# Seven iterations in the body of the engines' loop, nine turns in place of 63

## The diff under test

The body of the hardware loop holds the slots of seven iterations in a row, and the loop makes 9 turns. The iteration's number is formed from the counter of the turns.

```diff
 TURN = 6
+TURNS = 7
...
             for s in range(FIRST, TURN):
                 slot(0, s)
-            with eng.Fori(0, ITERATIONS - 1) as it:
-                for s in range(TURN, TURN + UNITS):
-                    slot(it, s)
+            with eng.Fori(0, (ITERATIONS - 1) // TURNS) as trip:
+                for r in range(TURNS):
+                    for s in range(TURN, TURN + UNITS):
+                        slot(trip * TURNS + r, s)
             for s in range(TURN, TURN + UNITS):
                 slot(ITERATIONS - 1, s)
```

## What the kernel has to compute

```python
emb = emb_tables[jnp.arange(26), sparse_idx]          # (B, 26, 64)
att = emb
for l in range(3):
    q, k, v = (split_heads(att @ w[l]) for w in (Wq, Wk, Wv))
    attn = softmax(einsum('hbik,hbjk->hbij', q, k))
    att = relu(merge(einsum('hbij,hbjd->hbid', attn, v)) + att @ Wres[l])
dnn_in = concat([X[:, 26:], emb.reshape(B, -1)])      # 13 + 26 * 64
h = relu(relu(dnn_in @ dnn_W1 + b1) @ dnn_W2 + b2)    # 256, then 128
logit = relu(X @ lin_W + lin_b) + concat([att.reshape(B, -1), h]) @ out_W
return sigmoid(logit)
```

## The kernel as it stood

| | before |
|---|---|
| median of 3 runs | 8444.18 us (8441.5 to 8449.73) |
| profiled execution, its own time | 8431.77 us |
| its span in the trace | 8429.9 us |
| mean granted TensorE clock | 0.97 |
| PE (TensorE matmul) busy | 8090.8 us, 96% |
| DVE (VectorE) busy | 5670.8 us, 67% |
| ACT (ScalarE) busy | 5815.7 us, 69% |
| POOL (GpSimd) busy | 4357.9 us, 52% |
| chain that ended last | PE 94%, issue 3%, POOL 2% |
| queue q8, kind instruction | 1212 packets, 19.86 MB, 1.0% |

### One profiled run, no edit

The page is one execution under the profiler, slowest core; times in us unless marked ns, Lnnn a source line. Parts: engine busy times, 40 slices in busy tenths (PEclk is TensorE's granted clock), DMA queues, the critical chain, the costliest instruction groups (busy, mean ns, idle before and its releaser), DMA issues.

```text
span 8429.9 us, 339120 instructions
## 1 busy us (share of the span) xinstructions
PE 8090.8 (96%) x135808; PEld 5583.3 (66%) x135808; DVE 5670.8 (67%) x10961; ACT 5815.7 (69%) x11649; POOL 4357.9 (52%) x5449
## 2 busy tenths in 40 slices
PE   7999999999999999999999999999999999999999
PEld 4666666666666666666666666666666666666666
DVE  5666666666666666666666666666666666666666
ACT  5676676676666766676666676676666766767666
POOL 7554555545555555455554455555545555455550
PEclk9999999999999999999999999999999999999999
DMA  3222222222222222222222222222222222222222
GB/s 77 61 65 62 63 67 62 65 65 62 66 63 63 66 62 66 64 63 66 62 65 64 62 67 62 63 66 62 66 64 62 66 63 65 64 62 67 61 63 52
DMA packets 411009, 538.89 MB, mean 64 GB/s; under 512 B 155241, under 2 KB 159798, under 8 KB 409654
## 3 DMA queue, kind: packets, MB, share of 16 engines
q1 hardware_dynamic: 303286, 409.64, 17.8%
q0 software_dynamic: 106496, 109.26, 7.4%
HBM read 115.58 MB, written 0.07 MB: 14 GB/s over the span
## 4 chain that ended last, share of the span: by engine, by line
PE 94%; issue 3%; POOL 2%; ACT 0%; DMA 0%; POOLq 0%; DVE 0%; SPq 0%
PE v_ps L352 20%; PE s_ps L431 15%; PE q_ps L339 15%; PE o_ps L443 13%; PE o_ps L362 13%; PE d_ps L381 8%; PE f_ps L405 3%; PE t_ps L315 3%; POOL rows L291 2%; PE d_ps L384 1%; PE f_ps L396 1%; PE k_ps L341 1%; POOL x_dnn L272 0%; PE f_ps L416 0%; ACT x L502 0%
## 5 line engine op out<-in xcount | busy, mean ns | idle before, releaser
L291 POOL DMA_INDIRECT rows<-in_table,idx_now x3328 | 3166.6, 951 | 3309.6 <-PE t_ps L315 2393.8
L573 DVE TENSOR_REDUCE row_max<-s_ps 128x16 f32<-128x416 f32 x1536 | 908.1, 591 | 2453.5 <-PE s_ps L431 2404.2
L471 ACT ACTIVATE k_bd<-k_ps 32x416 f32<-32x416 f32 x4608 | 2341.8, 508 | 53.6
L352 PEld LDWEIGHTS v_ps<-w_att,x 128*128 128x128 f32 x12288 | 1542.3, 196 | 1113.1 <-issue 1113.1
L352 PE MATMUL v_ps<-w_att,x 128*128 128x128 f32 x12288 | 1859.5, 295 | 59.0 <-issue 59.0
L339 PE MATMUL q_ps<-x,w_qk 64*64 64x416 f32 x6144 | 1461.2, 549 | 210.5 <-issue 210.2
L272 POOL COPY x_dnn<-x 64x208 f32<-64x208 f32 x2048 | 1171.7, 572 | 613.3 <-POOL x_dnn L272 397.2
L431 PEld LDWEIGHTS s_ps<-k_bd,q_sb 128*32 128x32 f32 x49152 | 1103.9, 110 | 547.7 <-issue 526.5
L431 PE MATMUL s_ps<-k_bd,q_sb 128*32 128x104 f32 x49152 | 1462.9, 258 | 0.0
L341 PE MATMUL k_ps<-x,w_qk 64*64 64x416 f32 x6144 | 1461.5, 549 | 0.0
L443 PE MATMUL o_ps<-pt_bd,v_sb 128*32 128x104 f32 x49152 | 1406.3, 253 | 0.0
(11 more groups left out here) (50 smaller groups left out, 5131.7 us busy)
## 6 DMA issues: line engine op xcount, KB each, us to landing
pt_bd<-pt_sb SPq DMA_DIRECT2D x6144, 64.0 KB
rows<-in_table,idx_now POOLq DMA_INDIRECT x3328
x_all<-in_xt SPq DMA_DIRECT2D x64, 39.0 KB
idx_all<-in_idx SPq DMA_DIRECT2D x1, 1664.0 KB, 7.4
w_emb<-in_w SPq DMA_DIRECT2D x2, 832.0 KB
out<-result SPq DMA_DIRECT2D x64, 1.0 KB
w_sb<-in_w SPq DMA_DIRECT2D x1, 128.0 KB
w_qk<-in_wq SPq DMA_DIRECT2D x2, 48.0 KB, 6.3
```

The source lines that it names most:

```text
L291: pool.indirect_dma_start(out=rows[:, g, halves[e]], out_offset=None, in_=table, in_offset=bass.IndirectOffsetOnAxis(ap=idx_now[:, at:at + ...
L352: last = pe.matmul(v_ps[:, g * PE_ROWS:(g + 1) * PE_ROWS], src[:, 4 * g:4 * g + 4, :], w_att[:, l, 0, :], start=True, stop=True)
L471: last = act.activation(to, keys, ACT.Copy)
```

## A guess before measuring

The prediction took TensorE to bound the kernel, busy for 8,090.8 of 8,429.9 us. Taking away 54 edges of 7.2 us saves 389 us, less a few us for surfacing waits: about 8,060 us, range 8,015 to 8,125.

## Timing with the edit

The kernel now needs 4.4% less time.

The kernel with seven iterations in the body takes 8072.12 us (median of four runs; 8071.09 to 8074.23) against 8446.95 us before (median of four, the three above and one more). The ratio is 0.9557, with a 95% interval of 0.954 to 0.9573: 374.8 us less, or 6.94 us for each of the 54 turns that are gone. The prediction was 8,060 us in a range of 8,015 to 8,125.

A forecast was written before the change was run, and what follows sets the result against it.

The forecast's parts named there:

- The gaps sit at the loop's edge and are TensorE's own: TensorE's "issue" gaps ahead of q_ps (210.2 us) and v_ps (59.0 us) are its jump back, about 4.3 us a turn.
- the instructions have to arrive anew: At the loop's edge TensorE jumps back and must get its instructions again; given as the reason for both "issue" gaps.
- Idling and clock: At the loop's edge, part of the cost is TensorE idling, part a clock near 1.2 GHz after it; no split given.
- The price of an edge, 7.2 us: Mean of two loop edges on TensorE, 7.8 and 6.6 us; times 54 turns taken away, 389 us go.
- The other engines have room: DVE and ACT are busy 67% and 69%, POOL 52%; a turn only 5% shorter leaves them room.
- a few us: Amount taken back from the 389 us gain for waits on other engines that surface.
- The way to the other side, register arithmetic: Wait values from trip x 7 + r overrun TensorE's sequencer: 0.3 us in 1,536 slots, 460 us added; slower 0.03.

## Review

### Why the prediction was right, and what it missed

**The gaps sit at the loop's edge and are TensorE's own: right.** The prediction read TensorE's idle time ahead of q_ps and v_ps, 269 us, as the price of jumping back at the end of each turn. With the seven-iteration body given to TensorE alone the kernel took 8072.95 us, with all four engines 8072.12 us, and with the three others alone 8427.19 us against 8427.81 us before. The main cause of the 374.8 us is therefore that TensorE jumps back over its long body 8 times in place of 62.

**Why a jump costs that.** Each of the 62 jumps held TensorE in its branch, 3.61 us in the median. A 16 KB instruction transfer fell inside every one of them, and the branch ended 1.40 us after its landing each time (standard deviation 0.05 us). A second stop of about 1 us followed ahead of v_ps. A jump inside a few instructions is another thing: a two-turn loop around one semaphore increment, put into each iteration, brought no new instruction transfer and cost 62 us in all, 1.0 us an iteration. That the instructions have to arrive anew was an argument in the prediction; the transfers in the trace and this run bear it out, and for jumps over a long body only. It rests on their times: no run changed the transfer alone.

**Idling and clock: right.** The prediction counted the slow slot behind the gap as part of the edge. Of the 360.1 us between the two traces, 202.7 are idling and 165.7 are the same matmuls at a higher granted clock, less 8.3 us of waits that grew. A stop of about the same length without any jump (TensorE waiting 3.8 us for VectorE at 54 places in the changed kernel) cost 318.7 us in a single run, 5.9 each: 3.4 us of added idling and 2.7 us of matmuls at a granted clock that fell towards its lower level, 1.2 GHz. Whoever had counted the idle rows alone would have forecast 54 x 4.3 = 230 us.

**The price of an edge, 7.2 us: near the mark, and the total by terms that offset each other.** The price was the mean of two edges, 7.8 and 6.6. Over all 62 edges of the kernel before, TensorE took 12.54 us in the mean from the start of the last o_ps group before the edge to the second q_ps behind it. Without an edge the same stretch takes 5.03 us. That is 7.51 us an edge, so 54 of them are 405 us, 16 more than the 389 us of the prediction. Three things took some of that back:
- At the 54 seams, where one iteration now follows another inside the body, TensorE has a new gap of 0.40 us, and the next slot starts 0.47 us late, 26 us in all. VectorE's reciprocal at the end of an iteration (0.94 us) delays its copy of k, on which TensorE's next q_ps waits. Before, at one edge in the trace, the copy ended at 4027.37 while TensorE stood still until 4030.68, so nothing showed. With the reciprocal replaced by a short copy the kernel took 8047.43 us, 25 us less (21 us between the traces), and these gaps were gone.
- TensorE's wait for GpSimd's x_dnn in the opening grew from 7.7 to 15.0 us, 7.3 us.
- The jumps that are left cost 8.8 us each in place of 7.5, about 10 us more over eight of them. They hold TensorE in its branch for 4.78 us, 1.2 us more than before, with two instruction transfers under way in place of one.

405 - 26 - 7 - 10 = 362 us, against 360.1 us between the traces.

**"The other engines have room": the step that was taken too lightly.** The prediction took back "a few us" for waits that surface, and wrote 389 us down to about 385. The two that surfaced are 26 and 7 us. Shares of 67% and 69% said nothing of the one slot in each iteration where VectorE has 1.5 us of extra work. The forecast came out 12 us low, which is within its range; against the 360.1 us between the traces its 385 us are 25 too many. That it came so near is partly luck: the edges were taken 16 us too cheap in all, and about 40 us of what was given back were left out or taken too small.

**The way to the other side, register arithmetic: no trace of it.** It was to cost 460 us if the form trip x 7 + r had overrun TensorE's sequencer. A normal slot takes 4.21 us after as before, and the gaps that came in, at the seams, went when VectorE's reciprocal was replaced.

**How far it goes.** With three iterations in the body and 21 turns the kernel took 8166.39 us: the gain follows the number of jumps, though not at one price. Measured over the same stretch as above, an edge costs 7.5 us with one iteration in the body, 8.5 with three and 8.8 with seven. The eight jumps that are left are worth some 8 x 8.8 = 70 us by this price, less about 4 us for the seams that would stand in their place. This is an estimate; a body without a loop was not tried.

### What to carry to other kernels

Where the longest-running engine idles for "issue" once in each turn of a hardware loop, price the edge by the time from the last group before it to the second group behind it, the slower clock included, and multiply by the jumps that go. Here it was enough to lengthen that engine's loop alone. Then look at what the other engines do around the edge, since its stop hides their late work: a rare instruction in one slot of VectorE surfaced as soon as TensorE no longer stood still. A share of busy time over the whole span does not show such a slot.

### What the runs showed of the hardware

- TensorE's branch back over one iteration took 3.61 us, over three 4.74 us and over seven 4.78 us; its branch back over a semaphore increment took 0.36 us. Those of VectorE, ScalarE and SyncE took 0.04 to 0.07 us, with one iteration in the body or seven, though with seven a queue of 8 KB instruction transfers became busy (15 packets before, 409 after).
- Two 16 KB instruction transfers that overlapped in TensorE's branch took 1.5 and 2.0 us, one alone 1.0 us (medians).
- A stop of 3.8 us was followed by a slot at a granted clock of 0.71; gaps of 0.66 us left TensorE's busy time as it was.
- The time with long turns varied little: 8071.09 to 8074.23 us for the changed kernel, and 8072.46 to 8073.06 us with TensorE's loop alone lengthened, timed on another occasion, where the kernel before ranged from 8421.39 to 8452.23 us over all its runs. With the short copy, two runs were 5.9 us apart.
